# Column-grouped scores and maxima, a looped PE program for the middle rows, and a reordered front of an attention and expert kernel

## The diff under test

Score tiles and the attention stage's maximum tiles are computed by four matmuls of 32 weight columns each, one for each quarter of the partitions, in place of one with 128. The PE program of sequences 1 and 2 becomes a loop. Weights are folded ahead of the first turned inputs and their load is issued first. In the index stage one operand becomes a bf16 table that POOL fills, a vector operation is replaced by a second accumulating matmul, and some remainders are moved. The first expert's maximum tiles move from its fc1 part to its fc2 part, its weights are loaded later, the second gather earlier, and the turning of the next expert's rows comes one slice later. The diff, cut to its core:

```diff
@@ -64,7 +64,8 @@
     i = np.arange(P)
     same = i[:, None] % E == i[None, :] % E
     parts = [np.eye(P), same, same & (i[:, None] < i[None, :]), np.tile(np.arange(LO), (P, 1)), i[:, None],
-             i[:, None] % (E // 2) == np.arange(E // 2)[None, :], i[:, None] // (E // 2) == np.arange(LO)[None, :]]
+             i[:, None] % (E // 2) == np.arange(E // 2)[None, :], i[:, None] // (E // 2) == np.arange(LO)[None, :],
+             P * (i[:, None] // (E // 2) == np.arange(LO)[None, :])]
     tables = [np.concatenate([np.tile(t[:, j % 2 * CH:(j % 2 + 1) * CH], (2, 1)) for j in range(4)]) for t in rope_tables()]
     return np.ascontiguousarray(np.concatenate([p.astype(np.float32) for p in parts + tables], 1))
 
@@ -168,6 +169,7 @@
         parts_h0 = sb("parts_h0", [P, 3, CH], BF16)
         V = sb("V", [P, NT, H, VW])
         Vg = sb("Vg", [P, 2, KT, G4, VW])
+        tiles = Vg[:, :, :, :, :].rearrange("p a k h d -> p (a k h d)")[:, 0:NT * HI * E // 4].bitcast(BF16).rearrange("p (t n) -> p t n", t=NT)
         marks = sb("marks", [P, RUN])
         idx = sb("idx", [P, E, 4], U32)
         scores = sb("scores", [P, RUN])
@@ -362,13 +363,12 @@
             def load_x(c):
                 sp.dma_start(xs[:, c, :, :], x_c[c, :, :, :]).then_inc(s[f"x_in{c}"], 16)
 
+            sp.dma_start(raw[:, 0:8 * D + 5 * P], folds).then_inc(s["raw_in"], 16)
+            sp.dma_start(col[:, :], cols).then_inc(s["raw_in"], 16)
             load_x(0)
             sp.dma_start(consts[:, 0:FIXED], const[:, 0:FIXED]).then_inc(s["const_in"], 16)
-            load_x(1)
-            load_x(2)
-            sp.dma_start(raw[:, 0:8 * D + 5 * P], folds).then_inc(s["raw_in"], 16)
-            sp.dma_start(col[:, :], cols).then_inc(s["raw_in"], 16)
-            load_x(3)
+            for c in range(1, 4):
+                load_x(c)
             sp.dma_start(w_gate[:, :, :], gate.rearrange("(k p) e -> p k e", p=P)).then_inc(s["gate_in"], 16)
             for c in range(4, NCH):
                 load_x(c)
@@ -418,10 +418,10 @@
                 store_base(c)
             for k in range(10):
                 store_parts(k)
-            sp.wait_ge(s["tok_ready"], 1)
+            store_parts(10)
+            sp.wait_ge(s["got_in0"], 64)
             load_expert(0, 0)
-            for k in range(10, 12):
-                store_parts(k)
+            store_parts(11)
             store_h0(0)
             sp.wait_ge(s["tab_out"], 16 * NCH)
             for c in range(2):
@@ -522,7 +522,11 @@
             pool.wait_ge(s["wtok_done"], 4)
             with nc.allow_non_contiguous_dma(reason="eight scores and two statistics of a token"):
                 nc.gpsimd.dma_start(table[:, D:ROW].rearrange("(t p) e -> p t e", p=P), wtok[:, :, :]).then_inc(s["wcol_out"], 16)
-            for k in range(11):
+            nc.gpsimd.tensor_copy(tiles[:, :, :], ramp[:, 0:NT].unsqueeze(2).broadcast_to([P, NT, HI * E // 2])).then_inc(s["tiles_done"], 1)
+            for k in range(8):
+                third_parts(k)
+            pool.wait_ge(s["hi_done_oh"], 2)
+            for k in range(8, 11):
                 third_parts(k)
 
             def head_rest(n):
@@ -555,12 +559,12 @@
             head_rest(0)
             third_parts(12)
             head_low(0)
+            gather(1)
             third_parts(13)
             head_rest(1)
             third_parts(14)
             head_low(1)
             third_parts(15)
-            gather(1)
             for e in range(E):
                 cc = e % 2
                 pool.wait_ge(s[f"got_in{cc}"], 64 * (e // 2 + 1))
@@ -676,14 +680,14 @@
                 last.then_inc(s["v_done"], 1)
 
             normalise_high(0)
+            act.wait_ge(s["folded"], 3)
+            nc.scalar.activation(w_q[:, :, :].rearrange("p k d -> p (k d)"), PS[:, 4, :], ACT.Copy).then_inc(s["w_done"], 1)
+            nc.scalar.activation(w_v[:, :, :].rearrange("p k d -> p (k d)"), PS[:, 6, :], ACT.Copy).then_inc(s["w_done"], 1)
             normalise_high(1)
             copy_xnT(0)
             normalise_high(2)
             copy_xnT(1)
             normalise_high(3)
-            act.wait_ge(s["folded"], 3)
-            nc.scalar.activation(w_q[:, :, :].rearrange("p k d -> p (k d)"), PS[:, 4, :], ACT.Copy).then_inc(s["w_done"], 1)
-            nc.scalar.activation(w_v[:, :, :].rearrange("p k d -> p (k d)"), PS[:, 6, :], ACT.Copy).then_inc(s["w_done"], 1)
             copy_xnT(2)
             normalise_high(4)
             copy_xnT(3)
@@ -887,17 +891,17 @@
                 nc.vector.tensor_scalar(step[:, :], step[:, :], 0.5, None, ALU.mult)
                 chain(nc.vector.tensor_scalar(nstep[:, :], nstep[:, :], 0.5, None, ALU.mult))
 
+            sum_weights()
             statistics(0)
             statistics(1)
             normalise_low(0)
             statistics(2)
             normalise_low(1)
-            sum_weights()
+            fold_weights()
             statistics(3)
             normalise_low(2)
             statistics(4)
             normalise_low(3)
-            fold_weights()
             statistics(5)
             normalise_low(4)
             statistics(6)
@@ -956,23 +960,22 @@
                 last = nc.vector.tensor_scalar(oh[:, :, :, l, :], hif_h, float(l * LO), None, ALU.is_equal)
             last.then_inc(s["oh_done"], 1)
             remainders(8)
+            remainders(9)
             for c in range(2):
                 dve.wait_ge(s[f"acc_out{c}"], 16 * (NCH // 2))
             for l in range(LO):
                 last = nc.vector.tensor_scalar(oh_lo[:, :, :, l, :], lof_h, float(l), None, ALU.is_equal)
             last.then_inc(s["oh_done"], 1)
-            remainders(9)
             dve.wait_ge(s["oh_done"], 1)
+            dve.wait_ge(s["tiles_done"], 1)
             for half in range(2):
                 nc.vector.tensor_tensor(out=oh_hi[:, half, :, 1, :, :].rearrange("p t l e -> p t (l e)"), in0=oh[:, half, :, :, :].rearrange("p t l e -> p t (l e)"),
-                                        in1=ramp[:, 0:NT].unsqueeze(2).broadcast_to([P, NT, HI * E // 2]), op=ALU.mult).then_inc(s["hi_done_oh"], 1)
+                                        in1=tiles[:, :, :], op=ALU.mult).then_inc(s["hi_done_oh"], 1)
             remainders(10)
+            dve.wait_ge(s["tok_ready"], 1)
+            nc.vector.tensor_tensor(out=tok, in0=PS[:, 2, 0:E * 2 * HI].rearrange("p (h w e) -> p h w e", h=2, e=E // 2),
+                                    in1=own_expert.unsqueeze(1).unsqueeze(1).broadcast_to([P, 2, 2 * HI, E // 2]), op=ALU.mult).then_inc(s["tok_done"], 1)
             remainders(11)
-            dve.wait_ge(s["tok_ready"], 1)
-            chain(nc.vector.tensor_tensor(out=tok, in0=PS[:, 2, 0:E * 2 * HI].rearrange("p (h w e) -> p h w e", h=2, e=E // 2),
-                                          in1=own_expert.unsqueeze(1).unsqueeze(1).broadcast_to([P, 2, 2 * HI, E // 2]), op=ALU.mult))
-            nc.vector.scalar_tensor_tensor(out=token, in0=tok[:, :, HI:2 * HI, :], scalar=float(P), in1=tok[:, :, 0:HI, :],
-                                           op0=ALU.mult, op1=ALU.add).then_inc(s["tok_done"], 1)
             dve.wait_ge(s["idx_ready"], 1)
             nc.vector.tensor_copy(idx[:, :, :].rearrange("p (h e) l -> p h l e", h=2), PS[:, 2, 0:E * 4].rearrange("p (h l e) -> p h l e", h=2, l=4)).then_inc(s["idx_done"], 1)
 
@@ -991,8 +994,8 @@
 
             rotate_head(0)
             remainders(12)
+            remainders(13)
             norm_rows(0, 0, 0)
-            remainders(13)
             rotate_head(1)
             remainders(14)
             yT_out(0)
@@ -1063,13 +1066,17 @@
             def expert(h, cc, more):
                 e = h * 2 + cc
                 chain.start(2 * e + done)
+                if e == 0:
+                    norm_rows(1, 0, 1)
                 for i in range(PER_EXPERT):
+                    if e == 0 and i == 2:
+                        yT_out(1)
                     dve.wait_ge(s["side_ready"], e * PER_EXPERT + i + 1)
                     max_into(0, bass.ds(e * PER_EXPERT + i, 1), 6).then_inc(s["side_done"], 1)
-                if more:
+                if e > 0 and more:
                     norm_rows(e + 1, h + cc, 1 - cc)
                     yT_out(e + 1)
-                else:
+                if not more:
                     run_side(lead_uses, MAXES, lead_bank, NG - 1, None)
                 dve.wait_ge(s[f"fc_in{cc}"], h * 64 + 64)
                 dve.wait_ge(s["parts_done"], THIRDS)
@@ -1119,8 +1126,6 @@
         def _(pe):
             pe.sem_inc(s["o_ready"], 1)
             mm = nc.tensor.matmul
-
-            pe.wait_ge(s["const_in"], 16)
 
             def turn_xn(c):
                 pe.wait_ge(s["xn_low_done"], c + 1)
@@ -1244,12 +1249,13 @@
                     last = mm(PS[:, 3, D:2 * D], rot[:, 0, kb * P:(kb + 1) * P], w_o[:, kb, :], start=kb == 0, stop=kb == KB - 1)
                 last.then_inc(s["bo_ready"], 1)
 
+            fold()
```

(48 more changed lines are left out.)

## What the kernel has to compute

```python
xn = layernorm(x)                                  # x: (4, 1024, 256)
# attention
ct_q, ct_kv = xn @ Wd_q + b, xn @ Wd_kv + b        # 256 -> 128
query = heads(ct_q @ Wu_q + b) + heads(rope(ct_q @ Wq_r + b))
key   = heads(ct_kv @ Wu_k + b) + heads(rope(xn @ Wk_r + b))
value = heads(ct_kv @ Wu_v + b)
attn  = softmax(query @ key.T / sqrt(16 + 128 + 128))      # per head, 1024 x 1024
out_a = merge(attn @ value) @ Wo + b
# experts, xf = xn as (4096, 256), 8 experts, 512 tokens each
scores = (tanh(xf @ gate_w.T) + 1) * 0.5
vals, idx = top_k(scores.T, 512)
y = layernorm(xf[idx]) * gamma + beta
h = gelu(y @ fc1.T + b1)                           # 256 -> 1024
o = (h @ fc2.T + b2) * vals                        # 1024 -> 256
out_e = xf.at[idx].add(o)
return x + out_a + out_e
```

## The kernel as it stood

| | before |
|---|---|
| median of 3 runs, us | 1219.45 (1219.16 to 1223.66) |
| profiled execution, its own time / its span, us | 1219.8 / 1217.9 |
| granted TensorE clock, mean | 0.994 |
| PE busy, us (share) | 1159.4 (95%) |
| PE weight loads busy, us | 489.8 (40%) |
| DVE busy, us | 818.7 (67%) |
| ACT busy, us | 682.7 (56%) |
| POOL busy, us | 193.8 (16%) |
| chain that ended last, share of PE / DVE | 82% / 11% |
| PE matmul and weight load instructions, each | 5916 |

### Its profile

How to read it: one execution, slowest core, us unless ns; L and a number is a source line. 1 busy time by engine, 2 the same in 40 slices (tenths; PEclk the granted TensorE clock), 3 DMA queues, 4 the chain that set the end, 5 groups by cost and what they waited for, 6 DMA issues and landing times.

```text
span 1217.9 us, 15337 instructions
## 1 busy us (share of the span) xinstructions
PE 1159.4 (95%) x5916; PEld 489.8 (40%) x5916; DVE 818.7 (67%) x1173; ACT 682.7 (56%) x1257; POOL 193.8 (16%) x144
## 2 busy tenths in 40 slices
PE   5999779999999999999999999999999999999998
PEld 5753336666666522232233322223322223422323
DVE  6479723333343788888877888887788888688812
ACT  4665331111111377776765767766576776567785
POOL 2525643444432200010000001000001000000000
PEclk9999989999999999999999999999999999999999
DMA  6744694777331103223031350330404213011001
GB/s 223 196 136 146 204 269 109 161 161 156 105 100 18 18 1 53 36 53 53 9 45 23 66 88 1 52 53 2 87 2 87 41 13 54 1 36 36 1 2 35
DMA packets 69032, 89.25 MB, mean 73 GB/s; under 512 B 9760, under 2 KB 52256, under 8 KB 68832
## 3 DMA queue, kind: packets, MB, share of 16 engines
q1 hardware_dynamic: 61584, 75.37, 28.1%
q0 software_dynamic: 7376, 12.92, 4.8%
HBM read 58.34 MB, written 29.52 MB: 72 GB/s over the span
## 4 chain that ended last, share of the span: by engine, by line
PE 82%; DVE 11%; ACT 2%; issue 1%; DMA 1%; POOL 1%; SPq 1%; ACTq 0%; DVEq 0%; POOLq 0%
PE PS L1447 19%; PE PS L1338 18%; PE PS L1486 17%; PE PS L1408 9%; PE PS L1424 8%; DVE marks L1003 5%; PE PS L1224 2%; PE PS L1379 2%; ACT expP L777 2%; PE PS L1344 1%; PE PS L1396 1%; DVE arena L853 1%; DVE arena L982 1%; DMA qkbuf<-qk 1%; PE PS L1206 1%
## 5 line engine op out<-in xcount | busy, mean ns | idle before, releaser
L1003 DVE TENSOR_REDUCE marks<-PS 128x1 f32<-128x1024 f32 x512 | 605.0, 1219 | 193.5 <-PE PS L1338 102.6
L777 ACT ACTIVATE expP<-PS 128x512 f32<-128x512 f32 x1024 | 531.6, 602 | 257.7 <-PE PS L1486 255.6
L1447 PE MATMUL PS<-expP,Vg 128*17 128x512 f32 x2048 | 269.5, 598 | 1.0 <-ACT expP L777 0.6
L1338 PE MATMUL PS<-arena 96*128 96x512 bf16 x512 | 153.7, 381 | 6.2 <-DVE marks L1003 6.2
L1486 PE MATMUL PS<-qkbuf 99*128 99x512 bf16 x512 | 157.3, 381 | 1.0 <-ACT expP L777 1.0
L1486 PE MATMUL PS<-arena 99*128 99x512 bf16 x512 | 155.2, 381 | 2.2 <-ACT expP L777 2.2
L750 ACT ACTIVATE arena<-PS,arena 128x512 f32<-128x512 f32 x64 | 44.0, 687 | 191.1 <-PE PS L1408 191.1
L1338 PE MATMUL PS<-qkbuf 96*128 96x512 bf16 x448 | 134.5, 381 | 7.8 <-DVE marks L1003 5.7
L1408 PE MATMUL PS<-arena,expP 128*128 128x512 f32 x256 | 121.8, 598 | 0.0
L1424 PE MATMUL PS<-expP,arena 128*128 128x256 f32 x512 | 114.2, 379 | 0.0
L537 POOL COPY Vg<-V 128x544 f32<-128x544 f32 x16 | 10.7, 712 | 643.9 <-PE PS L1447 643.9
(11 more groups left out here) (183 smaller groups left out, 798.0 us busy)
## 6 DMA issues: line engine op xcount, KB each, us to landing
expP<-fc SPq DMA_DIRECT2D x16, 1024.0 KB
qkbuf<-qk SPq DMA_DIRECT2D x96, 128.0 KB, 5.6
arena<-qk SPq DMA_DIRECT2D x96, 128.0 KB, 5.8
qk<-arena SPq DMA_DIRECT2D x16, 384.0 KB, 3.6
qk<-arena SPq DMA_DIRECT2D x16, 336.0 KB, 2.9
qkbuf<-x SPq DMA_DIRECT2D x8, 512.0 KB, 8.8
table<-qkbuf POOLq DMA_DIRECT2D x8, 512.0 KB, 7.5
acc<-expP SPq DMA_DIRECT2D x8, 512.0 KB, 3.0
```

The costliest lines, as they stand in the source:

```text
L777: nc.scalar.activation(expP[:, p % RING * PAIRS_KT + i // G4, i % G4, :], PS[:, score_bank(g, tile, last), :], ACT.Exp, scale=SCALE).then_ ...
L1003: return nc.vector.tensor_reduce(nmax[:, which, n], PS[:, bank:bank + 2, :].rearrange("p b k -> p (b k)"), AX.X, ALU.max, negate=True)
L1338: ins = mm(PS[:, bank + half, :], q[:, j, qt * P:(qt + 1) * P], k[:, j, half * 512:(half + 1) * 512], start=True, stop=True)
L1447: ins = mm(PS[LO * j:LO * j + VW, PVB, :], Vg[:, g % 2, kt, j, :], expP[:, p % RING * PAIRS_KT + i // G4, j, :], start=kt == 0, stop=kt == ...
```

## Forecast, written ahead of the run

PE was taken to bound the attention stage, losing time switching between whole and grouped matmuls. 1219 - 61 (switching) - 12 (front) - 4 (later experts) = 1142 us, between 1122 and 1180.

## On the chip

Run time went down by 4.2%.

| | before | after |
|---|---|---|
| median, us (4 runs each) | 1221.56 | 1170.38 (1167.05 to 1176.21) |
| ratio, 95% interval | | 0.9584 (0.9561 to 0.9606) |
| profiled execution, time / span, us | 1219.8 / 1217.9 | 1167.05 / 1165.1 |
| granted TensorE clock, mean | 0.994 | 0.996 |
| PE busy, us | 1159.4 | 1118.7 |

The account below looks back on a forecast made before the run.

Parts of the forecast that it names:

- The switching term: Attention stage: grouping scores and maxima leaves no switch except around transposes, saving 0.24 us a cycle, 61 us in all.
- the fourth score tile's wait for an exponential: Attention stage: second score pair takes 0.65 us against 0.59, waiting on exponentials; that wait will grow, so 0.24 us counted.
- waits worked out in registers: PE's loop has to work out its waits in registers, which nothing before shows; named within the way to a slower kernel.
- The first expert and the index stage: Front: bf16 operand for index products (7.04 us), one vector operation gone, no 6.17 us wait for queries and keys; together 12 us.
- The later experts: Four later experts wait some 1 us each for normed rows before turning them; the later slice removes that, 4 us.
- Folding the weights first: Front: folding the weights first delays the inputs as much as it relieves PE, so 0 us.
- The opposite case: Each of some 1,970 groups of four costs 0.1 us more than a whole matmul: near 1340 us; chance of slower 0.06.

## Afterwards

### Why the prediction was right, and where its terms were off

The forecast was 1142 us, within 1122 to 1180; measured was 1170.38 us. Direction and mechanism were right, and the gain was 51 in place of 77 us.

**The main cause** of the measured outcome is that the score and maximum tiles, which were matmuls over 128 columns, no longer alternate with the values matmuls in column groups. Each change between matmuls over 128 columns and groups of 32 costs PE 0.10 to 0.12 us, and a cycle of the attention stage had two. With whole tiles put back alone the kernel took 1205.6 us, 35 us more, and its cycle 2.88 in place of 2.67 us. With only half of the tiles grouped, which gives four changes a cycle, it took 1233.9 us, more than the 1220 us of the kernel before. A whole matmul and a group of four each occupy PE for 0.217 us, so nothing else about the groups is cheaper.

**The switching term was mis-sized.** The forecast was 0.24 us in each of 256 cycles, 61 us; the attention stage gained 34.2 us. Three things make up the difference:
- A plain cycle gained 0.205 us. The switches gave back 0.23 us, but the fourth score tile's wait for an exponential grew from 0.04 to 0.067 us. With exponentials of 384 columns the cycle fell further, to 2.59 us. The forecast had seen this wait and put it too low. 256 x 0.205 = 52.5 us.
- The loop cost 6 us: with PE's middle rows written out the kernel took 1164.0 us. The forecast feared waits worked out in registers; those are free here (2.67 us a cycle in and out of the loop). The cost is a stall at the one jump back, 4.9 us in the profile; another 1.2 us went to a group in which PE stood 0.73 us for no semaphore, just after an instruction load that came 15.1 us after the one before it, where 9 us is the average. The sum had no term for either.
- The remaining 12 us (52.5 - 4.9 - 1.2 - 34.2) were lost by multiplying a plain cycle's gain by all 256. Some 4.6 us are in 29 cycles with four transposes, which fell only from 3.42 to 3.37 us, since the transposes are still whole and now have grouped matmuls on both sides. Some 2.5 us are in 13 cycles near the end of a group, which lasted 3.26 us and now 3.21 to 3.29: there PE waits for maxima of DVE, 0.33 us before and 0.44 after (rows below), and gains little by being faster. In the last group, whose cycles have no maxima (most took 1.95 us before), 15 cycles fell by 0.5 us together. The forecast wrote "no switch is left except around the transposes" and then gave those cycles the full 0.24 us. That grouped transposes would bring this back was not tried.

PE in one of the 13 cycles, in the kernel before and in the changed one:

```profile
559.81 0.59 PE L1338 MATMUL PS<-qkbuf 96*128 96x512 bf16 x2 [0.33 <-DVE marks L1003]
...
533.15 0.62 PE L1341 MATMUL PS<-qkbuf 96*32 96x512 bf16 x8 [0.44 <-DVE marks L1006]
```

**The first expert and the index stage: 12 us forecast, about 10 measured.** The second expert's fc1 starts at 183.1 and not at 195.4 us, which is 12.3, but 2.1 of them are there before the bisections start, where the executions scatter. Counted from that start it comes after 138.6 and not 148.8 us. The cause is mainly the order, less the index stage: with the first expert's maximum tiles back in fc1 the kernel took 1180.5 us, 10 us more, with a wait of 9.56 us for queries and keys, and that fc1 came after 147.3 us, so all the rest was worth 1.5 us without the order. The bf16 operand of the index products, which the forecast counted on, does not show in the time: with float32 put back the kernel took 1169.7 us, the same.

**The later experts: 4 us forecast, 6.3 measured** (from 224.6 to 218.3 us between the second expert's fc1 and the first values matmul). The four waits of 1.0 us for normed rows are gone, and two at the end, of 0.97 and 0.57 us, became one of 0.46 us.

**Folding the weights first: 0 forecast, 0 seen.** The bisections began at 46.6 us before, and in seven profiled kernels with the new front between 44.5 and 49.0 us, on average at 46.3; one of these runs alone says nothing. The 18.6 us before the attention stage are thus 2.1 of scatter, 10.2 and 6.3.

**The opposite case did not come.** Four weight loads and four matmuls fit in the 0.217 us of one whole matmul; PE went from 5916 to 11842 matmuls, and its plain cycles are not held by their number. What the number does bring is twice the instructions to load (98 transfers of 16 KB and not 46), and with them, it seems, stalls of 0.5 to 2.9 us in some executions where such a load came late: one of 0.73 us in the changed kernel's profile, none in the kernel before or with whole tiles.

### What to carry to other kernels

When an engine is busy at 95%, compare the distance between starts in the pure and in the mixed sequence: here 0.23 of 2.88 us, 8% of the main loop, went to changes between whole and grouped matmuls, and came back by making all of them grouped. Do it for all that alternates or not at all, since a half-way version was slower than none. Then price each kind of cycle by itself, those with extra work above all, before multiplying by their number; and where a long program is turned into a loop, look for one stall where it jumps back, and set its few us against what the loop is for.

### What the runs showed of the hardware that was not expected

- A jump back of PE's program stopped it for 3.64 us beyond its queued work, with a granted clock of 0.66 in the 5 us after; leaving the loop showed a branch of 0.08 us. Two instruction transfers of 16 KB start 0.6 and 1.0 us after the branch does. With whole tiles, half as many instructions, the same jump stopped PE for 2.16 us.
- PE can also stand without a jump and without a semaphore: 2.93 us in one execution, after 16.6 us without an instruction transfer in which the DMA engines were 86% busy with data. The trace has the transfers under the queue kind "instruction"; that their lateness is the cause is read from their times and was not tested.
- VectorE and GpSimd slow each other. In the kernel before, the two index products took 4.21 and 2.91 us while GpSimd's subtractions ran; the timeline of GpSimd there:

```profile
116.72 5.16 POOL L505 TENSOR_TENSOR arena<-arena 128x1024 bf16<-128x1024 f32 x1 [4.61 <-ACT arena L667]
122.41 3.60 POOL L505 TENSOR_TENSOR arena<-arena 128x1024 bf16<-128x1024 f32 x1 [0.54 <-ACT arena L667]
130.65 2.12 POOL L505 TENSOR_TENSOR arena<-arena 128x1024 bf16<-128x1024 f32 x1 [4.63 <-ACT arena L667]
```

  The same subtraction takes 2.12 us where VectorE isn't at such work. In the changed kernel GpSimd waits for the products, and with the float32 operand put back they took 2.27 us each, against 1.22 us with bf16. So of the 4.7 us by which the products shrank, 2.6 go with the waiting of GpSimd and 2.1 with the type. No run took the waiting away alone.
